# One-hot tiles compared in place on ScalarE from destinations spread by DMA, instead of TensorE transposes of the mask

## The chip, the cores and the metric

One core of a Trainium2 chip runs the whole program. The metric is device time in microseconds (us), the median of three runs. TensorE (PE) multiplies matrices, with its weight loads shown apart as PEld; VectorE (DVE), ScalarE (ACT) and GpSimd (POOL) work on elements; SyncE (SP) issues transfers. Each engine runs its own instruction stream in order and waits on semaphores.

## The reference

A graph transformer block on 6250 nodes of 256 features and 206,250 edges sorted by destination. Cut to what matters:

```python
xn = layernorm(x)
# graph attention: s, d are the edges' source and destination nodes
q = tanh(xn @ Wq + bq);  k = xn @ Wk + bk                 # 25 columns each
w = sum(q[s] * k[d], axis=1) / 5                           # a score for each edge
alpha = exp(w - segment_max(w, d)[d]) / segment_sum(...)   # softmax over the edges of a destination
gnn = segment_sum(alpha[:, None] * xn[s], d)
# linear attention over all nodes, feed-forward of 1024, two layer norms -> mix
x = x + gnn + mix
# top-2 of 8 experts (256 -> gelu -> 256) on layernorm(x), added to x
```

## The kernel before

Nodes are cut into 49 blocks of 128 destinations (`NB`). The edges of a block, sorted, are a run of 36 tiles of 128 edges (`CH`), handled as 6 groups of 6 (`NG`, `GT`); the program reads where each run starts from a small table that it works out at the start (`ctl`). An edge sits on a partition, and for every tile `j` two matrices are needed:

- the far mask `farm[:, par, j, :]`, edges on partitions and the block's nodes in the columns: 0 where the edge's destination is the node and -2^100 elsewhere. VectorE makes it (L1162). It serves the maximum over the edges (L1188) and, through an exponential on ScalarE (L642, stages w0 to w8 of four tiles each), the weights that TensorE aggregates with (L826, a0 to a8);
- the one-hot tile `onehot[:, j, :]`, nodes on partitions and edges in the columns: 1 where they meet. It serves TensorE to hand each edge its node's key (L799, stages k0 to k5) and at the end the maximum (L810, stage me).

The second is the first turned round. TensorE transposes six mask tiles into a bank (L788, stages t0 to t5, two banks in turn), and one ScalarE instruction per group brings them out as `mask / BIG + 1` (L629, stages e0 to e5). There is one `onehot` buffer: me of a block is the last reader of it, and e0 of the next block the first writer.

The set-up (0 to about 92 us) normalises the rows, makes queries and keys and stores them. Then comes the front (t, e, k, maximum) of block 0, order `AHEAD`, woven with 23 steps of the key-value sum of the linear attention ("+", L778 and L769), then the order `FIRST` with the other 28. From there the same step is repeated, 47 times, in the order `ORDER`: the aggregation of block s, the dense layers of block s-1, the last two expert pairs of block s-2 and the front of block s+1:

```python
ORDER = """xt t0 q qphi w0 y2 w1 e0 s2 att y3 w2 s3 a0 attT nb t1 k0 e1 w3 a1 o w4 t2 a2 w5 e2 a3 w6 a4 c x1T w7 t3
           e3 k1 f1a k2 f1b k3 f2a t4 f2b e4 a5 w8 a6 a7 a8 t5 e5 mg k4 xmT lg h0 rt h1 k5 h2 y0 cT mx h3 mt cb2 s0
           y1 s1 me""".split()
```

Every engine takes from this row the stages that it has a part in, in this order. q, att, o: attention of block s-1 (L882, L889, L902); attT, x1T, xmT: a transpose on TensorE (L868) that ScalarE brings out (L657); f1a, f1b, f2a, f2b: feed-forward (L913, L920, ScalarE L672); h0 to h3, y0 to y3: experts (L940, L847, ScalarE L686, with a table load ahead of h0 and one back after h3); mx, mt, me: the block's maximum (L1198, L805, L810). SP's own order in a step, by its lines: indices of the edges of block s+2 (L413, L414, after the exponent's bias of block s), the result (L478), keys and own rows (L450, L456), then inputs of the dense layers (L459, L462, L463). GpSimd gathers the rows of the edges' sources, 36 instructions a block (L542), each group as soon as the aggregation has freed its buffer.

## Time and profile before

| | us |
|---|---|
| median of 3 runs (lowest, highest) | 2642.49 (2639.51, 2645.24) |
| the profiled execution | 2642.09 |
| its span, first to last instruction | 2640.3 |

Busy time in the span: PE 2538.4 us (96%), PEld 2232.1 (85%), DVE 2096.9 (79%), POOL 1710.1 (65%), ACT 1449.0 (55%). The mean granted clock of TensorE is 0.994.

How to read it: a group row names the line of the kernel, the engine, the operation, what is written and read, its shape and its count. A timeline row has the start in us, the length of the merged run in us, and in brackets how long the engine sat idle before it and who released it. The profile counts two matmul instructions for each matmul of float32, so `x24` at L826 is twelve tiles. Neighbouring matmuls overlap in their pipeline: in the timeline their lengths overlap, in the chain of waits each piece holds only the time by which it moves the chain on. The second is what an instruction costs the engine.

### The profile page before, as it was taken

To read this page: it belongs to the slowest core of one execution; us is meant where nothing else is said; L and a number is where in the kernel's file an instruction comes from. 1 tells how busy PE (TensorE), PEld (TensorE's weight loads), DVE (VectorE), ACT (ScalarE), POOL (GpSimd) and SP (SyncE) were. 2 spreads that over 40 slices of the span, in tenths; PEclk is the share of its full clock that TensorE was granted. 3 is DMA by queue.
4 is the path that set the end of the run, shared out by engine and by line. 5 is a ranking of instruction groups with operands and counts; after the bars stand their busy time and mean duration, and the time that the engine had idled before them with its cause. 6 is when DMAs were issued, how large, how long until landed. Compare 5 with 4: busy or idle time off the path is not lost.

```text
span 2640.3 us, 60229 instructions
## 1 busy us (share of the span) xinstructions
PE 2538.4 (96%) x21564; PEld 2232.1 (85%) x21565; DVE 2096.9 (79%) x8538; ACT 1449.0 (55%) x4100; POOL 1710.1 (65%) x1779
## 2 busy tenths in 40 slices
PE   6788999999999999999999999999999999999997
PEld 6555888888888888888888888888888888888886
DVE  6545788888888888888888888888888888888864
ACT  5344655655555556556565555565565565555653
POOL 0473577677776776776776777777777767777600
PEclk9999999999999999999999999999999999999998
DMA  9773344444444444444444444444444444444500
GB/s 264 251 226 105 99 123 129 122 123 129 120 124 128 120 125 126 122 129 122 124 128 120 124 129 118 125 127 121 126 125 125 128 120 124 131 117 125 123 9 5
DMA packets 170895, 333.84 MB, mean 126 GB/s; under 512 B 55896, under 2 KB 112608, under 8 KB 170080
## 3 DMA queue, kind: packets, MB, share of 16 engines
q0 software_dynamic: 84768, 256.61, 36.3%
q1 hardware_dynamic: 77856, 58.48, 7.4%
...
## 4 chain that ended last, share of the span: by engine, by line
PE 90%; ACT 4%; DVE 3%; DMA 2%; issue 1%; SPq 0%; DVEq 0%; ACTq 0%
PE bank_agg L826 29%; PE bank_d L940 14%; PE bank_d L913 7%; PE bank_d L920 7%; PE bank_d L847 6%; PE bank_scores L799 4%; PE bank_t L788 4%; PE bank_agg L847 4%; PE bank_d L778 2%; PE bank_d L882 2%; PE bank_max L810 2%; PE bank_d L902 2%; ACT onehot_t L629 1%; PE bank_d L889 1%; PE bank_d L740 1%; DMA block_x<-xn_turned 1%
## 5 line engine op out<-in xcount | busy, mean ns | idle before, releaser
L542 POOL DMA_INDIRECT gathered_rows<-node_table,src_idx x1764 | 1704.4, 966 | 734.0 <-issue 553.4
L826 PE MATMUL bank_agg<-gathered_rows,weights 128*128 128x257 f32 x3528 | 806.6, 383 | 0.0
L826 PEld LDWEIGHTS bank_agg<-gathered_rows,weights 128*128 128x128 f32 x3528 | 664.3, 191 | 91.4 <-issue 2.4
L642 ACT ACTIVATE weights<-far_mask,exp_bias 128x128 f32<-128x128 bf16 x1764 | 554.4, 388 | 227.9 <-PE bank_agg L826 227.9
L1188 DVE SCALAR_TENSOR_TENSOR max_partial<-far_mask,scores,max_partial 128x128 f32<-128x128 bf16 x1470 | 409.5, 347 | 8.4
L629 ACT ACTIVATE onehot_t<-bank_t 128x768 bf16<-128x768 bf16 x294 | 234.9, 800 | 280.5 <-PE bank_t L788 280.5
L940 PE MATMUL bank_d<-xn_t,w_expert 128*128 128x128 f32 x3136 | 385.4, 279 | 0.0
L1162 DVE TENSOR_SCALAR far_mask<-iota_b,dst_local 128x128 bf16<-128x128 bf16 x1764 | 378.2, 266 | 5.5 <-DVE dst_local L1149 0.3
L940 PEld LDWEIGHTS bank_d<-xn_t,w_expert 128*128 128x128 f32 x3136 | 364.3, 193 | 6.6
L686 ACT ACTIVATE h_ff<-bank_d,col_vectors 128x128 f32<-128x128 f32 x588 | 162.9, 378 | 79.2 <-PE bank_d L940 78.6
L913 PE MATMUL bank_d<-xn_t,w_ff 128*128 128x128 f32 x1568 | 200.0, 281 | 0.9 <-ACT xn_t L657 0.9
L920 PE MATMUL bank_d<-w_ff,h_ff 128*128 128x256 f32 x784 | 191.4, 387 | 0.0
L847 PE MATMUL bank_d<-w_expert,h_ff 128*128 128x256 f32 x784 | 185.3, 379 | 0.0
L913 PEld LDWEIGHTS bank_d<-xn_t,w_ff 128*128 128x128 f32 x1568 | 183.8, 193 | 1.6 <-ACT xn_t L657 1.6
L799 PE MATMUL bank_scores<-block_keys,onehot_t 128*128 128x25 bf16 x5292 | 178.5, 174 | 0.0
L799 PEld LDWEIGHTS bank_scores<-block_keys,onehot_t 128*128 128x128 bf16 x5292 | 171.3, 96 | 8.1 <-issue 6.3
L788 PE MATMUL bank_t<-ident_b,far_mask 128*128 128x128 bf16 x1764 | 147.6, 220 | 20.9 <-DVE far_mask L1162 19.9
L788 PEld LDWEIGHTS bank_t<-ident_b,far_mask 128*128 128x128 bf16 x1764 | 119.6, 98 | 45.0 <-DVE far_mask L1162 23.4
L672 ACT ACTIVATE h_ff<-bank_d,col_vectors 128x128 f32<-128x128 f32 x392 | 112.0, 368 | 81.4 <-PE bank_d L913 81.4
L847 PEld LDWEIGHTS bank_d<-w_expert,h_ff 128*128 128x128 f32 x784 | 141.5, 190 | 15.2
L920 PEld LDWEIGHTS bank_d<-w_ff,h_ff 128*128 128x128 f32 x784 | 141.3, 190 | 15.3
L1264 DVE TENSOR_SCALAR ln_small<-ln_small 128x1 f32<-128x1 f32 x441 | 120.2, 273 | 11.0
...
## 6 DMA issues: line engine op xcount, KB each, us to landing
gathered_rows<-node_table,src_idx POOLq DMA_INDIRECT x1764, 3.1
own_rows<-node_table SPq DMA_DIRECT2D x49, 128.5 KB, 2.1
...
block_x<-xn_turned SPq DMA_DIRECT2D x49, 128.0 KB, 2.9
xn_t_loaded<-xn_turned SPq DMA_DIRECT2D x49, 128.0 KB, 2.2
block_x<-in_xpad SPq DMA_DIRECT2D x49, 128.0 KB, 2.9
block_x<-node_table SPq DMA_DIRECT2D x49, 128.0 KB, 3.2
out<-result SPq DMA_DIRECT2D x49, 128.0 KB, 2.6
```

The costliest lines, as they stand in the source:

```text
L542: nc.gpsimd.indirect_dma_start(out=rows[:, par, j, :], out_offset=None, in_=table, in_offset=bass.IndirectOffsetOnAxis(ap=src_i[:, place, ...
L629: nc.scalar.activation(onehot[:, g * GT:(g + 1) * GT, :], b_t[g % 2][:, :, :], ACT.Identity, bias=1.0, scale=1.0 / BIG).then_inc(G["oh"][0 ...
L642: ins = nc.scalar.activation(wgt[:, j % (RING * PT), :], farm[:, par, j, :], ACT.Exp, bias=ebias[:, par, j:j + 1])
L788: ins = pe.transpose(b_t[g % 2][:, j, :], farm[:, par, g * GT + j, :], identb[:, :])
L799: ins = pe.matmul(b_s[:, j * SM:(j + 1) * SM], onehot[:, g * GT + j, :], kcur[:, par, a * SM:(a + 1) * SM], start=(a == 0), stop=(a == 2))
L826: ins = pe.matmul(b_a[:, 0:AGG], wgt[:, j % (RING * PT), :], rows[:, par, j, 0:AGG], start=(j == 0), stop=(j == CH - 1))
L847: ins = pe.matmul(b_y[p][:, e * D:(e + 1) * D], hex_[p][:, e, m, :], s_e2[:, 2 * p + e, m, :], start=(m == 0), stop=(m == 1))
L913: ins = pe.matmul(b_d[1 + half][:, m % 4 * P:(m % 4 + 1) * P], s_w1[:, c, m * P:(m + 1) * P], xt[:, c, :], start=(c == 0), stop=(c == 1))
L920: ins = pe.matmul(b_d[0][:, 0:D], hff[:, m, :], s_w2[:, m, :], start=(m == 0), stop=(m == FC - 1))
L940: ins = pe.matmul(b_d[1 + p % 2][:, (2 * e + m) * P:(2 * e + m + 1) * P], s_e1[:, 2 * p + e, c, m * P:(m + 1) * P], xt[:, c, :], start=(c ...
L1162: return v.tensor_scalar(farm[:, par, j, :], iota_b[:, :], dloc[:, j:j + 1], -BIG, ALU.not_equal, ALU.mult)
L1188: ins = v.scalar_tensor_tensor(mx[:, k, :], farm[:, par, j, :], score[:, j:j + 1], mx[:, k, :], ALU.add, ALU.max)
```

## The change

- The program's start narrows all destinations to 16-bit integers on GpSimd and stores them as one row `dst_row` in memory.
- SP spreads the destinations of a block's 4608 edges over all 128 partitions: six DMAs of 128 x 768 16-bit numbers (192 KB each), straight into the memory of the `onehot` tiles that they will become (`spread_dst`). It waits for me of the block before.
- ScalarE turns them in place, two instructions a group: `|destination - node|`, with the partition's node as bias, then `relu(1 - that)`, after a semaphore that the first has finished.
- TensorE's transposes of the mask (t0 to t5) are gone from its stream. VectorE still makes the masks.
- At the start the node rows come by 4 loads instead of 7, three small VectorE operations make `node_id`, and a few semaphores are merged.

The core of the diff:

```diff
+        dst_row = nc.dram_tensor("dst_row", (1, NT * P), I16).ap()
+        spread = onehot[:, :, :].rearrange("p a b -> p (a b)").bitcast(I16)
+        node_id = sb("node_id", [P, NB])
-STATS = [(0,), (1, 2), (3, 4), (5, 6)]
-XW = NB // XC
+LOADS = [(0, 7), (7, 21), (21, 35), (35, NB)]
...
@@ sync
+            def spread_dst(s, G, extra=0):
+                lo = sp.value_load(ctl[0:1, bass.ds(s, 1)], min_val=0, max_val=EDGES // P)
+                for g in range(NG):
+                    edge = nc.s_assert_within((lo + (extra + g * GT)) * P, 0, (NT - GT) * P, skip_runtime_bounds_check_because=(
+                        "a chunk starts at one of its block's tiles, before the padding"))
+                    sp.dma_start(spread[:, g * GT * P:(g + 1) * GT * P],
+                                 dst_row[0:1, bass.ds(edge, GT * P)].broadcast_to([P, GT * P])).then_inc(G["dst"][g], 16)
...
             def step(s, par):
+                if s + 1 < NB:
+
+                    sp.wait_ge(M["me"][0], at(M["me"], s))
+                    spread_dst(s + 1, M)
                 if s + 2 < NB:
                     load(s + 2, par)
...
+            sp.wait_ge(s_d16_w, 16)
             further_chunks(sp, further, lambda b: sp.nop(), keys_and_state)
+            spread_dst(0, M)
             sp.wait_ge(f_ks, 16)
...
@@ gpsimd
+            pool.wait_ge(s_dn, 16)
+            nc.gpsimd.tensor_copy(dst16, dn[:, :, :].rearrange("p a b -> p (a b)")).then_inc(s_d16, 1)
+            pool.wait_ge(s_d16, 1)
+            pool.dma_start(dst_row.rearrange("a (p c) -> (a p) c", p=P), dst16).then_inc(s_d16_w, 16)
...
@@ scalar
-            def onehots(s, G, g):
-                act.wait_ge(G["tr"][0], at(G["tr"], s, g + 1))
-
-                nc.scalar.activation(onehot[:, g * GT:(g + 1) * GT, :], b_t[g % 2][:, :, :], ACT.Identity,
-                                     bias=1.0, scale=1.0 / BIG).then_inc(G["oh"][0], 1)
+            def onehots(s, G, g, node=None):
+                act.wait_ge(G["dst"][g], s * G["dst_landed"] + G["dst_landed"])
+                if node is not None:
+                    fence(act)
+                group = spread[:, g * GT * P:(g + 1) * GT * P]
+                gap = onehot[:, g * GT:(g + 1) * GT, :].rearrange("p a b -> p (a b)")
+                nc.scalar.activation(gap, group, ACT.Abs, bias=node_id[:, s:s + 1] if node is None else node).then_inc(G["gap"][0], 1)
+                act.wait_ge(G["gap"][0], at(G["gap"], s, g + 1))
+                nc.scalar.activation(gap, gap, ACT.Relu, bias=1.0, scale=-1.0).then_inc(G["oh"][0], 1)
...
@@ tensor
-            def turn_mask(s, par, G, g):
-                pe.wait_ge(G["far"][0], at(G["far"], s, g + 1))
-                if g >= 2:
-
-                    pe.wait_ge(G["oh"][0], at(G["oh"], s, g - 1))
-                for j in range(GT):
-                    ins = pe.transpose(b_t[g % 2][:, j, :], farm[:, par, g * GT + j, :], identb[:, :])
-                ins.then_inc(G["tr"][0], 1)
...
-                parts = {f"t{g}": (lambda g=g: turn_mask(f, par, M, g)) for g in range(NG)}
-                parts.update({f"k{g}": (lambda g=g: keys(f, par, M, g)) for g in range(1, NG)})
+                parts = {f"k{g}": (lambda g=g: keys(f, par, M, g)) for g in range(1, NG)}
...
@@ vector
+            v.tensor_scalar(cols[:, 7:8], coli[:, 0:1], 1.0 / P, None, ALU.mult)
+            v.tensor_scalar(node_id[:, :], i_up[:, 0:NB], float(P), float(-P), ALU.mult, ALU.add)
+            v.tensor_scalar(node_id[:, :], node_id[:, :], cols[:, 7:8], -1.0, ALU.add, ALU.mult)
```

How TensorE's stream stands in a repeated step, from the transpose before k0 to the second half of the feed-forward. Before:

```order
L868 MATMUL bank_d<-ident_f,attn 128x128 x2
L788 MATMUL bank_t<-ident_b,far_mask 128x128 x6
L799 MATMUL bank_scores<-block_keys,onehot_t 128x25 x18
L826 MATMUL bank_agg<-gathered_rows,weights 128x257 x4
L902 MATMUL bank_d<-w_mix_o,xn_t 128x256 x2
L788 MATMUL bank_t<-ident_b,far_mask 128x128 x6
L826 MATMUL bank_agg<-gathered_rows,weights 128x257 x12
L868 MATMUL bank_d<-ident_f,block_rows 128x128 x2
L788 MATMUL bank_t<-ident_b,far_mask 128x128 x6
L799 MATMUL bank_scores<-block_keys,onehot_t 128x25 x18
L913 MATMUL bank_d<-xn_t,w_ff 128x128 x8
```

And now the same stretch:

```order
L892 MATMUL bank_d<-ident_f,attn 128x128 x2
L824 MATMUL bank_scores<-block_keys,onehot_t 128x25 x18
L850 MATMUL bank_agg<-gathered_rows,weights 128x257 x4
L926 MATMUL bank_d<-w_mix_o,xn_t 128x256 x2
L850 MATMUL bank_agg<-gathered_rows,weights 128x257 x12
L892 MATMUL bank_d<-ident_f,block_rows 128x128 x2
L824 MATMUL bank_scores<-block_keys,onehot_t 128x25 x18
L937 MATMUL bank_d<-xn_t,w_ff 128x128 x8
```

The three blocks of six transposes in this stretch are gone (six in a step); nothing else has moved on TensorE. After x1T (the second `ident_f` row) only k1 now stands ahead of the feed-forward.

ScalarE between the weights w4 and w7 of a step, before (`bank_t` holds the transposed masks):

```order
L642 ACTIVATE weights<-far_mask,exp_bias 128x128 [waits m_weights_used]
L642 ACTIVATE weights<-far_mask,exp_bias 128x128 x3
L629 ACTIVATE onehot_t<-bank_t 128x768 [waits m_mask_transposed]
L642 ACTIVATE weights<-far_mask,exp_bias 128x128 [waits m_weights_used]
L642 ACTIVATE weights<-far_mask,exp_bias 128x128 x3
L657 ACTIVATE xn_t<-bank_d 128x256 [waits d_x1_transposed]
```

And now:

```order
L676 ACTIVATE weights<-far_mask,exp_bias 128x128 [waits m_weights_used]
L676 ACTIVATE weights<-far_mask,exp_bias 128x128 x3
L662 ACTIVATE onehot_t<-onehot_t,node_id 128x768 [waits m_dst_spread_2]
L664 ACTIVATE onehot_t<-onehot_t 128x768 [waits m_dst_compared]
L676 ACTIVATE weights<-far_mask,exp_bias 128x128 [waits m_weights_used]
L676 ACTIVATE weights<-far_mask,exp_bias 128x128 x3
L691 ACTIVATE xn_t<-bank_d 128x256 [waits d_x1_transposed]
```

Each one-hot group is two instructions instead of one, the second waiting for the first; the rest keeps its place.

SP at the start of a step, now (the last row of the step before stands first):

```order
L481 DMA block_x<-node_table 128x256
L427 TENSOR_LOAD control [waits m_shift_spread]
L427 ISA x2
L431 ISA
L431 DMA onehot_t<-dst_row 128x768
...
L431 DMA onehot_t<-dst_row 128x768
L420 TENSOR_LOAD control [waits m_exp_bias_ready]
L420 ISA x2
L423 REGISTER_ALU
L423 DMA src_idx<-in_src_t 128x36
L424 DMA dst_idx<-in_dst_t 128x36
```

Before, the load of `control` for the indices followed the first of these rows directly. The wait for me (`m_shift_spread`), another load and six DMAs now stand between.

## Rows read from the trace of the kernel before

**Rows 1.** The page: chain that ended last, share of the span by line

```profile
PE bank_agg L826 29%; PE bank_d L940 14%; PE bank_d L913 7%; PE bank_d L920 7%; PE bank_d L847 6%; PE bank_scores L799 4%; PE bank_t L788 4%; PE bank_agg L847 4%; PE bank_d L778 2%; PE bank_d L882 2%; PE bank_max L810 2%; PE bank_d L902 2%; ACT onehot_t L629 1%; PE bank_d L889 1%; PE bank_d L740 1%; DMA block_x<-xn_turned 1%
```

**Rows 2.** Windows: stretch, its length, busy of each engine, clock, DMA share, GB/s

```profile
92.00:170.00 78.00, 62.77 (x357) 34.43 (x357) 41.15 (x140) 29.37 (x74) 57.35 (x60) 0.98 0.82 272
170.00:265.00 95.00, 84.84 (x477) 53.08 (x478) 49.26 (x182) 44.02 (x123) 46.09 (x48) 0.96 0.42 116
1300.00:1350.00 50.00, 49.45 (x457) 44.47 (x454) 41.46 (x171) 29.16 (x85) 36.09 (x38) 1.00 0.46 124
1381.00:1383.00 2.00, 1.96 (x11) 1.40 (x9) 0.61 (x3) 1.71 (x7) 1.58 (x2) 1.00 0.89 235
```

**Rows 3.** Timeline of TensorE: a5 to a8 in two steps that follow each other

```profile
1309.01 7.10 PE L826 MATMUL bank_agg<-gathered_rows,weights 128*128 128x257 f32 x32
1357.46 7.10 PE L826 MATMUL bank_agg<-gathered_rows,weights 128*128 128x257 f32 x32
```

**Rows 4.** Chain of waits, pieces in order: start, us, what

```profile
1307.05 0.34 PE bank_t L788 x6
...
1331.47 0.36 PE bank_t L788 x6
...
1342.79 5.26 PE bank_agg L826 x24
```

**Rows 5.** Timeline of ScalarE and TensorE around x1T (a2 to f1a)

```profile
1344.61 1.28 ACT L642 ACTIVATE weights<-far_mask,exp_bias 128x128 f32<-128x128 bf16 x4 [1.71 <-PE bank_agg L826]
1345.80 0.78 ACT L629 ACTIVATE onehot_t<-bank_t 128x768 bf16<-128x768 bf16 x1
1346.49 1.26 ACT L642 ACTIVATE weights<-far_mask,exp_bias 128x128 f32<-128x128 bf16 x4
1348.30 0.38 ACT L657 ACTIVATE xn_t<-bank_d 128x256 f32<-128x256 f32 x1 [0.54 <-PE bank_d L868]
1348.89 2.03 PE L913 MATMUL bank_d<-xn_t,w_ff 128*128 128x128 f32 x16
```

**Rows 6.** The page: the group of the weights on ScalarE, mean ns of one

```profile
L642 ACT ACTIVATE weights<-far_mask,exp_bias 128x128 f32<-128x128 bf16 x1764 | 554.4, 388 | 227.9 <-PE bank_agg L826 227.9
```

**Rows 7.** Timeline: gelu of h0 and h1, and h2 on TensorE

```profile
1321.06 2.18 ACT L686 ACTIVATE h_ff<-bank_d,col_vectors 128x128 f32<-128x128 f32 x8
1322.26 2.05 PE L940 MATMUL bank_d<-xn_t,w_expert 128*128 128x128 f32 x16
```

**Rows 8.** Timeline of SP around the start of a step, two steps; and ScalarE's e0

```profile
1331.30 1.29 SPq L462 DMA_DIRECT2D block_x<-in_xpad  x1
...
1336.22 0.79 ACT L629 ACTIVATE onehot_t<-bank_t 128x768 bf16<-128x768 bf16 x1
...
1380.23 0.49 SPq L463 DMA_DIRECT2D block_x<-node_table  x1
1381.56 0.34 SPq L413 DMA_DIRECT2D src_idx<-in_src_t  x1
```

**Rows 9.** The page: DMA issues, KB each, median us from issue to landing

```profile
own_rows<-node_table SPq DMA_DIRECT2D x49, 128.5 KB, 2.1
block_x<-node_table SPq DMA_DIRECT2D x49, 128.0 KB, 3.2
gathered_rows<-tile_range SPq DMA_DIRECT2D x2, 832.0 KB, 10.9
```

**Rows 10.** Timeline of GpSimd: the first gather of a block

```profile
1342.37 0.94 POOL L542 DMA_INDIRECT gathered_rows<-node_table,src_idx  x1 [2.94 <-PE bank_agg L826]
```

**Rows 11.** Waits of TensorE from 170 to 290 us: total, times, longest

```profile
PE bank_t L788 <- DVE far_mask L1162: 7.9, 6, 4.2
```

**Rows 12.** Chain of waits after an idle stretch of TensorE, and a later one

```profile
172.49 0.77 PE bank_t L788 x6
173.27 3.20 PE bank_agg L826 x8
...
178.63 1.73 PE bank_agg L826 x8
```

78 lines of the change are left out of this document (41 added, 37 removed).

## The prediction

> **What bounds the kernel now.** I read the chain of waits by line first [rows 1]. It runs through TensorE's lines nearly everywhere, and the transposes of the mask (bank_t L788) hold 4% of the span, some 106 us. The windows come next [rows 2]: from 1300 to 1350 us TensorE is busy for 49.45 of 50 us at full clock, VectorE for 41.46, GpSimd for 36.09, ScalarE for 29.16. The timeline gives the period of the repeated step: a5 to a8 start at 1309.01 and at 1357.46, 48.45 us apart [rows 3]; 47 such steps make 2277 of the 2640 us. In them TensorE's instructions follow each other almost without a gap, so what leaves its stream counts in full, until another engine's result is late. That is what has to be worked out, since ScalarE gets more to do and a transfer is added in front of it.
>
> **What the transposes give back.** A group of six takes 0.34 us of the chain, the one after me 0.36 [rows 4]. Six groups: 5 x 0.34 + 0.36 = 2.06 us a step. (The length of the merged runs would say 0.50 each; it counts the pipeline twice.) At most 47 x 2.06 = 97 us.
>
> **What the one-hot groups cost ScalarE.** Before, e2 starts at 1345.80 and w6 at 1346.49, so a group takes 0.69 us of its stream [rows 5]. Now there are two instructions over 768 columns. An evacuation of 256 columns takes 0.38 us and one of 768 takes 0.78 [rows 5]: 0.8 ns a column. The first new one has a column as bias; the weights have that too, at 128 columns and 388 ns [rows 6], so 0.388 + 640 x 0.0008 = 0.90 us. The second, without such a column, takes 0.79 or so. The second must wait until the first is over (I take 0.04 us, between 0 and 0.1), and 0.1 us overlaps with what follows. Together 1.63 us, or 0.94 more a group and 5.6 more a step; ScalarE then works some 34 of 47 us. Its mean load is no bound, its place in the order can be. Bounds for an operand that the trace doesn't show on this engine (16-bit integers): a group at 1.4 to 1.9 us.
>
> *At x1T.* The weights w5 can't start before a2 has freed their buffer (1344.61, idle 1.71 us until PE L826); then come e2, w6 and the evacuation of x1T, for which ScalarE was free 0.54 us early, at 1347.76 [rows 5]. With 0.94 us more in e2 it is free at 1348.70, with the overlap 1348.61, and the evacuation ends at 1348.99. TensorE, with t3 gone between x1T and k1, wants to start f1a at 1348.89 - 0.34 = 1348.55 and can at about 1349.02 [rows 5]. Loss 0.47 us a step: t3's gain is gone and 0.13 more. With a group at 1.4 us it is 0.24, at 1.9 it is 0.74.
>
> *At h2.* From f2b's end to the gelu of h0 VectorE and ScalarE do not depend on t5: two layer norms, the merge and k4's scores, then the router's maximum, all queued behind each other, then exponential and table load. Four of the eight gelu instructions are over after about 1.15 of their 2.18 us, at 1322.2, and h2, which overwrites their bank, starts at 1322.26 [rows 7]. It can't start earlier, so t5's 0.34 us is turned into a wait there. Bounds: 0.2 to 0.34 lost. The early e5 helps the evacuation of xmT, but that ends in the same wait.
>
> The other groups (t0, t1, t2, t4) I count in full. After t0 the path q, ScalarE, VectorE, attention moves as a whole. f1a's evacuation now stands behind the longer e3 and comes 0.8 us late, but f2a needs it only after k2, f1b and k3.
>
> **What the spread costs.** SP must wait for me, which ends at 1331.47, or 1379.92 one period on [rows 3, 4]. SP is issuing the dense inputs then and is free at 1380.72; from there to an index issue with the same load of a start value took 0.84 us (1381.56) [rows 8]. So the first group's DMA goes out 1.6 us after me. A load of 128 KB lands in 3.2 us (median) or 2.1 [rows 9]. Mine has 192 KB and queues behind three others, when the DMA share is 0.89 at 235 GB/s [rows 2]; I take 3.4, so the data is there 5.0 us after me. e0 started 4.75 us after me (1336.22) [rows 8], and without t0 wants to at 4.39. It is 0.6 us late. How much of that is covered: from e0 to w5 lie 8.39 us, in which three weight groups (1.19 each), two one-hot groups (0.69) and one evacuation (0.38) fill 5.33, so 3.06 are idle; two longer groups take 1.88 and the missing t1 and t2 take 0.68, and 0.5 us is left [rows 5, 8]. So 0.1 us shows in an ordinary step. In some steps SP is held longer: L462 took 1.29 us at 1331.30, where one period on it was over by 1380.23 [rows 8]; of 14 steps that I looked at 3 were like that, and add 0.8 each. Mean exposure 0.1 + 0.17, taken as 0.25 us. The later groups are asked for only every few us and follow at under 1.3 us each. Bounds: 0 with the landing of 2.1; with that of the broadcast of the tile ranges, 10.9 us [rows 9], 7.6 us a step.
>
> The Trainium skill, "DMA: Bandwidth & Descriptors", section "Rules for kernel authors", speaks against this change: issue a DMA early and wait for it late, so that its fixed cost lies beside work. Here it can't be issued before me, since the buffer is read until then, and its first use follows within 5 us. The page's fixed cost of about 2.0 us, as an estimate, would put the data at 3.6 us after me plus the time of the bytes, under e0's 4.39, and the loss at 0; the rows above say more, and the sum goes by them.
>
> What stands behind on SP, the indices for block s+2, goes out about 3 us later and behind 1.2 MB. The gather that needs it starts at 1342.37, 10.9 us after me, having waited 2.94 us for the aggregation [rows 10]; it may start a us late. GpSimd's work is 48.45 - 2.94 = 45.5 us a step against a new step of 47.5, and rows are gathered a whole step ahead of their use, so this costs nothing.
>
> **The rest.** Fronts 0 and 1 stand outside the 47 steps. From 170 to 290 us TensorE waits 7.9 us, in 6 waits, for masks that it only transposes [rows 11]; these go, with 2 us of transposes. But the key-value chain through VectorE and ScalarE is as long as before, so I take 6 us of gain. From 92 to 170 us the DMA share is 0.82 at 272 GB/s [rows 2], and 1.2 MB more at that rate is 4 us; half of it, 2 us, is taken as lost. The set-up's four loads, the narrowing on GpSimd (which waits for the block ranges anyway) and three small VectorE instructions: between -1 and +2, taken as 0.
>
> **The sum.** 2.06 - 0.47 - 0.34 - 0.25 = 1.00 us a step, times 47 is 47; plus 6 - 2 = 4; so 51 us off. The profiled execution took 2642.1 us (its span 2640.3 and 1.8 around it), which is the median of the runs to 0.4 us. Forecast 2591 us.
>
> **Rivals.**
> *A, nearly all is gained:* the ScalarE pair is near 1.4 us, other waits are absorbed further on. For it: ScalarE is idle for 42% of a step. Against: the waits at x1T and h2 had almost nothing left in the trace. 47 x 1.9 + 8 = 97 off: 2545 us.
> *B, the spread lands late, slower than before:* the place is e0 at the start of each step, and through ScalarE's queue x1T. Each us of landing beyond 3.3 costs one; from 1.25 us of exposure a step, a landing at 4.5 us, the change loses. At 5.5 us, exposure is 2.1 instead of 0.25: +0.9 a step, 2642 + 42 - 4 = 2680. If it stops TensorE for 2 us, its clock follows: after waits at the masks the eight aggregations took 3.20 us, where 1.73 is normal [rows 12], and 1.5 us a step more is 2750. For it: the queue is at 0.89 at that moment, 128 rows read the same 1536 bytes, and the only broadcast with a landing took 10.9. Against: that was four times as much in a full queue.
> *C, GpSimd becomes the bound:* 45.5 us leave 2 us. If the added traffic lengthens its instructions by 6%, the step is 48.2 and the time 2630. Against: per instruction it took 57.35/60 = 0.96 us at a DMA share of 0.82 and 36.09/38 = 0.95 at 0.46 [rows 2].
>
> **How the numbers follow.** Forecast's case 0.64 (its own range 2568 to 2614), A 0.12, B 0.12, C and a gain under 15 us from other waits 0.12. The range for 8 in 10 is 2554 to 2628. Runs of this kernel tell 0.2%, 5 us, from no change: faster 0.83, the same 0.05, slower 0.12.
>
> **What would show it.** In the changed profile: a step of 47.4 us; no bank_t in the chain; x1T's evacuation starting right after w6 and TensorE idle about 0.5 us before f1a until ScalarE; a wait of 0.3 us before h2 until the gelu; e0 waiting for a DMA in some steps, by less than 1 us; the ScalarE pair at 0.90 and 0.79 us; the spread landing in 3 to 3.5 us; GpSimd's wait for the aggregation shorter than 2.94. I am wrong if the landing is above 4.5 us, if the pair takes over 2 us, or if VectorE's scores hold TensorE at k1 to k3.

## The result, and the profile after

The changed kernel takes 2625.25 us (median of 4 runs, 2624.57 to 2632.1) against 2642.86 us (4 runs, 2639.51 to 2645.24) on the same chip: ratio 0.994, 95% interval 0.992 to 0.996. It is 17.6 us faster. The forecast was 51 us faster, 2591 us, so about a third of the gain came.

The execution that was profiled took 2632.1 us, 7 us above the others of the changed kernel; all that follows from its trace carries these 7 us. Its span is 2630.3 us. The heads of its page, in the order of the page: busy time of each engine; the chain that ended last, by engine and by line; groups of instructions (busy us, mean ns | idle before, and what ended it); DMA landing.

```profile
PE 2459.8 (94%) x19800; PEld 2142.3 (81%) x19801; DVE 2099.4 (80%) x8541; ACT 1703.8 (65%) x4394; POOL 1712.3 (65%) x1781
PE 35%; ACT 26%; DVE 23%; DMA 9%; SPq 4%; issue 3%; DVEq 0%; ACTq 0%
ACT weights L676 10%; DMA onehot_t<-dst_row 8%; PE bank_d L964 7%; PE bank_d L937 7%; PE bank_d L944 7%; ACT onehot_t L662 5%; ACT onehot_t L664 4%; PE bank_d L871 3%; DVE ln_small L1288 3%; DVE max_partial L1212 3%; PE bank_d L812 2%; ACT L720 2%; PE bank_agg L850 2%; ACT h_ff L720 2%; DVE ln_small L1289 2%
L662 ACT ACTIVATE onehot_t<-onehot_t,node_id 128x768 bf16<-128x768 int16 x294 | 272.8, 928 | 91.6 <-DMA onehot_t<-dst_row 91.6
L664 ACT ACTIVATE onehot_t<-onehot_t 128x768 bf16<-128x768 bf16 x294 | 247.9, 843 | 9.3
L937 PE MATMUL bank_d<-xn_t,w_ff 128*128 128x128 f32 x1568 | 201.6, 282 | 25.3 <-ACT xn_t L691 25.3
L824 PE MATMUL bank_scores<-block_keys,onehot_t 128*128 128x25 bf16 x5292 | 177.6, 174 | 38.4 <-ACT onehot_t L664 38.1
onehot_t<-dst_row SPq DMA_DIRECT2D x294, 192.0 KB, 4.2
```

Against [rows 1]: bank_t is gone, and the aggregation, which held 29% of the chain, holds 2%. A transfer now stands second, with 8%. ScalarE's weights, which stand behind it in ScalarE's queue, come first: the chain has moved from TensorE's stream to "transfer, then ScalarE's queue". The group L662 shows it from the other side: before 294 instructions it waited 91.6 us, all of it for this transfer; 71.0 us of it come in the repeated steps, once in each, before e0. (The landing of 4.2 is a median over all six transfers of a block. Only the first is waited for, and below "landing" means that one.) TensorE in turn waits 38.1 us for one-hots and 25.3 us for x1T.

The windows (length, busy us and count of PE, PEld, DVE, ACT, POOL, clock, DMA share, GB/s) answer to [rows 2]:

```profile
1300.00:1350.00 50.00, 48.52 (x403) 43.05 (x402) 41.83 (x173) 32.80 (x85) 36.74 (x39) 1.00 0.53 149
1040.00:1048.00 8.00, 6.07 (x38) 5.20 (x39) 3.85 (x20) 7.19 (x17) 2.13 (x3) 0.79 0.44 155
1042.00:1044.00 2.00, 2.00 (x22) 1.72 (x23) 1.33 (x6) 2.00 (x6) 0.00 (x0) 0.50 0.73 251
```

TensorE has 0.93 us less work in 50 us and more holes. The second row is a bad moment: TensorE busy for 6.07 of 8 us, at a granted clock of 0.79. The third, inside it, shows what that mean is made of: 0.50, the lower level of 1.2 GHz, granted from 1041.8 to 1045.2, and 2.4 GHz for the rest.

**The repeated step.** I take a step from one merge into the residual on VectorE (before L1345, after L1369) to the next. Of the 48 steps so bounded, the last two are short, as the work runs out; the other 46 are the same stretch in every kernel below. Before, they were 48.45 to 48.53 us, mean 48.47. After, they scatter from 47.33 to 51.27, mean 48.33. So a step gained 0.14 us in the profiled execution, 6.4 us in all; the first merge comes 3.1 us earlier (291.3 to 288.2), the last two steps are 0.8 longer and the tail 1.3 shorter, which makes the 10.0 us between 2642.1 and 2632.1. The unprofiled runs gained 7 more. A step 1.00 us shorter was forecast, from this mean 47.47.

**An ordinary late step in the chain of waits** (start, us, what):

```profile
1321.98 0.49 DVE block_rows L1298
1322.49 0.33 SPq L477
1322.86 0.49 SPq L480
1323.39 0.43 SPq L481
1323.88 0.27 SPq L427
1324.59 3.97 DMA onehot_t<-dst_row
1328.58 0.94 ACT onehot_t L662
1329.54 0.85 ACT onehot_t L664
...
1339.90 0.28 ACT xn_t L691
1340.22 2.05 PE bank_d L937 x16
```

Read it from the top. VectorE's L1298 releases the buffer of the dense inputs; SP issues their three loads (L477, L480, L481), then reads the destination offset into a register (L427), then issues the spread at 1324.59. The data is there 3.97 us later. From 1328.58 ScalarE runs without a gap through one-hots, weights and two evacuations to x1T at 1339.90, and f1a starts on TensorE right behind. me (L835) had ended at 1323.03: the wait for me is not what holds the spread, SP's own queue is. Where e0 is later, x1T and the step are later by the same amount: with e0 5.44 us after me a step took 47.60, with 6.50 it took 48.64 and with 7.37 it took 49.53. In nearly every step the length is e0 plus 42.15 us. Three steps are longer than that, by 1.2 to 1.5 us, and they are the three in which the granted clock fell to 0.50, each time for 3.4 us: together they cost some 4 us, 0.09 of the 1.23 us a step that are priced below.

One of the three, with e0 7.8 us after me (51.20 us), in the chain:

```profile
1032.02 0.75 SPq L480
...
1034.33 5.63 DMA onehot_t<-dst_row
```

One load took 0.75 us to issue in place of 0.43, the landing was 5.63 us, and TensorE stood before k0:

```profile
1041.93 0.64 PE L824 MATMUL bank_scores<-block_keys,onehot_t 128*128 128x25 bf16 x18 [2.55 <-ACT onehot_t L664]
```

The clock falls just before that stop of 2.55 us ends, as the windows above show. Five of the 46 steps had e0 more than 7 us after me, and in three of them the clock fell: with e0 7.02, 7.74 and 7.80, not with 7.37 and 7.73.

### The profile page after: what moved, and what is told of

Same layout as the page of the kernel before. It is cut to its first block, busy times and chain, and to the rows that moved or that the text cites. A ratio compares the mean times of both kernels' runs of the same rounds, so it can differ in the third digit from the quotient of the medians.

```text
span 2630.3 us, 57829 instructions
## 1 busy us (share of the span) xinstructions
PE 2459.8 (94%) x19800; PEld 2142.3 (81%) x19801; DVE 2099.4 (80%) x8541; ACT 1703.8 (65%) x4394; POOL 1712.3 (65%) x1781
## 4 chain that ended last, share of the span: by engine, by line
PE 35%; ACT 26%; DVE 23%; DMA 9%; SPq 4%; issue 3%; DVEq 0%; ACTq 0%
ACT weights L676 10%; DMA onehot_t<-dst_row 8%; PE bank_d L964 7%; PE bank_d L937 7%; PE bank_d L944 7%; ACT onehot_t L662 5%; ACT onehot_t L664 4%; PE bank_d L871 3%; DVE ln_small L1288 3%; DVE max_partial L1212 3%; PE bank_d L812 2%; ACT L720 2%; PE bank_agg L850 2%; ACT h_ff L720 2%; DVE ln_small L1289 2%
## 5 line engine op out<-in xcount | busy, mean ns | idle before, releaser
L676 ACT ACTIVATE weights<-far_mask,exp_bias 128x128 f32<-128x128 bf16 x1764 | 544.4, 387 | 146.0 <-PE bank_agg L850 146.0
L662 ACT ACTIVATE onehot_t<-onehot_t,node_id 128x768 bf16<-128x768 int16 x294 | 272.8, 928 | 91.6 <-DMA onehot_t<-dst_row 91.6
L664 ACT ACTIVATE onehot_t<-onehot_t 128x768 bf16<-128x768 bf16 x294 | 247.9, 843 | 9.3
L824 PEld LDWEIGHTS bank_scores<-block_keys,onehot_t 128*128 128x128 bf16 x5292 | 173.4, 96 | 64.1 <-issue 54.7
L937 PE MATMUL bank_d<-xn_t,w_ff 128*128 128x128 f32 x1568 | 201.6, 282 | 25.3 <-ACT xn_t L691 25.3
L824 PE MATMUL bank_scores<-block_keys,onehot_t 128*128 128x25 bf16 x5292 | 177.6, 174 | 38.4 <-ACT onehot_t L664 38.1
L944 PE MATMUL bank_d<-w_ff,h_ff 128*128 128x256 f32 x784 | 181.1, 384 | 0.0
L691 ACT ACTIVATE xn_t<-bank_d 128x256 f32<-128x256 f32 x147 | 54.2, 369 | 166.0 <-PE bank_d L892 166.0
L944 PEld LDWEIGHTS bank_d<-w_ff,h_ff 128*128 128x128 f32 x784 | 145.0, 190 | 17.7
```

Of the source, the lines that this page charges most:

```text
L662: nc.scalar.activation(gap, group, ACT.Abs, bias=node_id[:, s:s + 1] if node is None else node).then_inc(G["gap"][0], 1)
L664: nc.scalar.activation(gap, gap, ACT.Relu, bias=1.0, scale=-1.0).then_inc(G["oh"][0], 1)
L676: ins = nc.scalar.activation(wgt[:, j % (RING * PT), :], farm[:, par, j, :], ACT.Exp, bias=ebias[:, par, j:j + 1])
L824: ins = pe.matmul(b_s[:, j * SM:(j + 1) * SM], onehot[:, g * GT + j, :], kcur[:, par, a * SM:(a + 1) * SM], start=(a == 0), stop=(a == 2))
L937: ins = pe.matmul(b_d[1 + half][:, m % 4 * P:(m % 4 + 1) * P], s_w1[:, c, m * P:(m + 1) * P], xt[:, c, :], start=(c == 0), stop=(c == 1))
L944: ins = pe.matmul(b_d[0][:, 0:D], hff[:, m, :], s_w2[:, m, :], start=(m == 0), stop=(m == FC - 1))
```

## The experiments

Each was timed beside the kernel before, whose medians there were 2642.5, 2643.28, 2644.13 and 2643.22. "Issue" is the start of the first spread transfer, "e0" that of the first one-hot instruction, both as means of the repeated steps counted from the end of me. "Waits" counts the steps, of 46, in which e0 waited for the transfer. "Landing" is the mean from issue to arrival over all 46; where e0 waits, it starts 0.02 us after the arrival. x10's trace does not tell the arrival, only that e0 started 3.36 us after the issue on the mean. Where e0 waits for nothing it starts 4.45 us after me.

| kernel | time, us | ratio, 95% | step | issue | e0 | waits | landing |
|---|---|---|---|---|---|---|---|
| after | 2625.25 | 0.994 [0.992, 0.996] | 48.33 | 1.70 | 6.08 | 46 | 4.36 |
| x1_loads_after | 2575.98 | 0.9749 [0.9733, 0.9766] | 47.13 | 0.76 | 4.60 | 11 | 3.67 |
| x2_early | 2575.47 | 0.9744 [0.9728, 0.9761] | 47.10 | 0.19 | 4.45 | 0 | 3.60 |
| x3_distinct | 2601.38 | 0.985 [0.9834, 0.9867] | 47.61 | 1.55 | 5.42 | 44 | 3.84 |
| x4_e2_later | 2665.89 | 1.0083 [1.0066, 1.01] | 49.06 | 1.63 | 6.37 | 46 | 4.72 |
| x6_reorder | 2561.1 | 0.9681 [0.9665, 0.9697] | 46.76 | 0.19 | 4.45 | 0 | 3.60 |
| x7_delay | 2582.39 | 0.9771 [0.9754, 0.9787] | 47.22 | 1.33 | 5.01 | 41 | 3.66 |
| x8_one_act | 2557.68 | 0.9675 [0.9659, 0.9692] | 46.75 | 0.19 | 4.45 | 0 | 3.53 |
| x9_turns | 2650.03 | 1.0028 [1.0019, 1.0038] | 48.67 | 0.19 | 4.75 | 0 | 3.52 |
| x10_delay_distinct | 2572.97 | 0.9737 [0.9721, 0.9753] | 47.12 | 1.16 | 4.52 | 5 | at most 3.36 |
| x11_early_only | 2616.09 | 0.99 [0.9883, 0.9916] | 48.06 | 1.62 | 5.90 | 46 | 4.25 |
| x12_ahead_of_loads | 2613.69 | 0.9887 [0.987, 0.9903] | 48.02 | 1.10 | 5.85 | 45 | 4.73 |

**x1_loads_after.** SP's dense loads of a step move behind its spread and index transfers.

```diff
             def step(s, par):
                 if s + 1 < NB:
                     sp.wait_ge(M["me"][0], at(M["me"], s))
                     spread_dst(s + 1, M)
                 if s + 2 < NB:
                     load(s + 2, par)
+                if s >= 2:
+                    sp.wait_ge(d_eu[0], at(d_eu, s - 2, 1))
+                    load_xt(s, par)
+                    load_x(s, par)
...
-                if 1 <= s < NB - 1:
-                    sp.wait_ge(d_eu[0], at(d_eu, s - 1, 1))
-                    load_xt(s + 1, 1 - par)
-                    load_x(s + 1, 1 - par)
```

> The changed kernel, but SP issues the three 128 KB loads of the dense inputs of a block in the next step, behind the six spread DMAs and the indices, instead of just ahead of them. Theory Q (the spread lands late because it is issued late and queues behind those loads): first spread DMA 0.8 us after me instead of 1.5, landing 3.0 to 3.4 us instead of 4.2, e0 no longer waiting for it more than 0.2 us, step 47.1 to 47.3 us instead of 48.3 on average, no steps over 49, time 2570 to 2580. Rival R (one 1536-byte row read 128 times is slow by itself): landing stays at 4 us or more; e0 still waits 0.3 us or more, step 47.3 to 47.6. Rival S (the double ScalarE work is what costs, the lateness of the data is hidden): no change, 2625.

Measured 2575.98 us, 49 less than after. Nothing of ScalarE's or TensorE's work has changed, so these 49 us were the transfer's lateness. Two things changed at once: the issue is 0.93 us earlier, since SP is not busy with the loads, and the landing, 3.67, is 0.69 us shorter. It lies between the 3.0 to 3.4 of theory Q and the 4 or more of rival R. The SP timeline has the spread first and the loads behind it:

```profile
1298.03 2.96 SPq L431 DMA_DIRECT2D onehot_t<-dst_row  x6
...
1302.62 0.42 SPq L477 DMA_DIRECT2D xn_t_loaded<-xn_turned  x1
1303.09 0.42 SPq L480 DMA_DIRECT2D block_x<-in_xpad  x1
1303.55 0.43 SPq L481 DMA_DIRECT2D block_x<-node_table  x1
```

**x2_early.** As x1, and the offset is read into its register before SP waits for me.

```diff
-            def spread_dst(s, G, extra=0):
+            def spread_dst(s, G, extra=0, free=None):
                 lo = sp.value_load(ctl[0:1, bass.ds(s, 1)], min_val=0, max_val=EDGES // P)
+                if free is not None:
+                    sp.wait_ge(M["me"][0], at(M["me"], free))
...
-                    sp.wait_ge(M["me"][0], at(M["me"], s))
-                    spread_dst(s + 1, M)
+                    spread_dst(s + 1, M, free=s)
```

> As x1_loads_after, and the load of the block's start value stands ahead of the wait for me, so that the first spread DMA goes out some 0.1 us after me. Theory Q: the data is there before e0 wants it; if x1 is already fully covered nothing more is gained (within 3 us of x1), if x1 leaves a wait, it is gone here. Rival R: each 0.6 us of earlier issue shows, so up to 0.5 us a step or 20 us better than x1. Rival S: 2625.

Measured 2575.47 us, step 47.08 to 47.28. The issue is 0.58 us earlier than in x1 and buys nothing more, since in x1 the data was already in time in 35 of 46 steps. (The second transfer of a block, with the first ahead of it, lands after 4.85 us, the first after 3.60.) What is left is the wait at x1T, and a small one at h2. First the groups in the page of x2; none of the 20.6 us is waited in the 46 steps:

```profile
L661 ACT ACTIVATE onehot_t<-onehot_t,node_id 128x768 bf16<-128x768 int16 x294 | 272.0, 925 | 20.6 <-DMA onehot_t<-dst_row 20.6
L936 PE MATMUL bank_d<-xn_t,w_ff 128*128 128x128 f32 x1568 | 202.2, 283 | 18.8 <-ACT xn_t L690 18.8
```

Then its timeline of ScalarE (start, us, what, and the idle time before with what ended it):

```profile
1309.78 1.28 ACT L675 ACTIVATE weights<-far_mask,exp_bias 128x128 f32<-128x128 bf16 x4 [0.40 <-PE bank_agg L849]
1310.96 0.92 ACT L661 ACTIVATE onehot_t<-onehot_t,node_id 128x768 bf16<-128x768 int16 x1
1311.91 0.84 ACT L663 ACTIVATE onehot_t<-onehot_t 128x768 bf16<-128x768 bf16 x1
1312.66 1.26 ACT L675 ACTIVATE weights<-far_mask,exp_bias 128x128 f32<-128x128 bf16 x4
1313.83 0.36 ACT L690 ACTIVATE xn_t<-bank_d 128x256 f32<-128x256 f32 x1
```

And that of TensorE:

```profile
1313.26 0.60 PE L823 MATMUL bank_scores<-block_keys,onehot_t 128*128 128x25 bf16 x18
1314.25 2.05 PE L936 MATMUL bank_d<-xn_t,w_ff 128*128 128x128 f32 x16 [0.38 <-ACT xn_t L690]
```

This is the place of [rows 5]: ScalarE starts w5 when a2 frees its buffer, then e2, w6 and x1T follow each other, and TensorE waits. The 0.38 us in brackets start where the overlapping k1 ends; counted from start to start, k1 holds 0.46 us of the stream where f1a follows at once (before: 1348.43 to 1348.89), and here f1a comes 0.98 us after it on the mean. With 0.02 that f1a loses at its own start, the wait costs 0.54 us a step. A one-hot pair holds ScalarE for 12.66 - 10.96 = 1.70 us.

**x3_distinct.** After, with the spread transfers reading 128 different rows (of the padded features) instead of one row 128 times; the one-hots are then meaningless, the bytes and instructions the same.

```diff
                     sp.dma_start(spread[:, g * GT * P:(g + 1) * GT * P],
-                                 dst_row[0:1, bass.ds(edge, GT * P)].broadcast_to([P, GT * P])).then_inc(G["dst"][g], 16)
+                                 dst_row[0:1, bass.ds(edge, GT * P)].broadcast_to([P, GT * P]) if not isinstance(s, int) else
+                                 xpad.rearrange("a b -> (a b)").bitcast(I16)[(s * NG + g) % 32 * P * GT * P:((s * NG + g) % 32 + 1) * P * GT * P].rearrange("(p c) -> p c", p=P)).then_inc(G["dst"][g], 16)
```

> The changed kernel, but the spread DMAs of the 49 first chunks read 128 different rows of 1536 bytes from the node inputs instead of one row for all partitions; sizes, counts, waits and places unchanged. The one-hot tiles are then made of other numbers, so keys and shifts are not the block's. Theory Q: landing stays at 3.9 to 4.3 us and the time at 2620 to 2630. Rival R: landing falls to 3.2 us or less and the step by 0.8 us, time 2585 to 2595.

Measured 2601.38 us, landing 3.84 instead of 4.36, between what theory Q and rival R expected. In the profiled executions reading one row 128 times costs 0.5 us of landing. These two executions lie 7 us above and 8 us below the medians of their kernels; the medians are 24 us apart, 0.52 us a step, where the profiled steps are 0.72 apart, so 0.3 to 0.5 is what can be said. Distinct rows behind the same loads are still late.

**x4_e2_later.** After, with e2 behind x1T: this should free x1T of the longer pair.

```diff
-ORDER = """xt t0 q qphi w0 y2 w1 e0 s2 att y3 w2 s3 a0 attT nb t1 k0 e1 w3 a1 o w4 t2 a2 w5 e2 a3 w6 a4 c x1T w7 t3
+ORDER = """xt t0 q qphi w0 y2 w1 e0 s2 att y3 w2 s3 a0 attT nb t1 k0 e1 w3 a1 o w4 t2 a2 w5 a3 w6 a4 c x1T e2 w7 t3
```

> The changed kernel with one stage moved in the order: e2 stands behind x1T instead of behind w5, so that the evacuation that the feed-forward waits for has 1.7 us less of ScalarE's work ahead. Theory Q with the path that I read in the trace (from the late e0 ScalarE works without a gap up to x1T, so lateness goes one for one into the step): x1T comes 1.7 us earlier, TensorE no longer waits at f1a; what is left are the waits at k0 where e0 starts later than 5.6 us after me; step 46.6 to 47.0, time 2555 to 2575. Rival P (only the 0.47 us that I had predicted at x1T is to be had there, the lateness costs elsewhere): 2600 to 2608. Rival: e2 later holds back k2 or e3 and nothing is gained, 2620 or more.

Slower than before, 2665.89 us, where theory Q expected 2555 to 2575. Most of the wait at f1a is gone, but others are in its place; the page of x4:

```profile
L824 PE MATMUL bank_scores<-block_keys,onehot_t 128*128 128x25 bf16 x5292 | 177.9, 174 | 60.6 <-ACT onehot_t L664 60.6
L937 PE MATMUL bank_d<-xn_t,w_ff 128*128 128x128 f32 x1568 | 201.1, 282 | 2.5 <-ACT xn_t L691 0.9
L944 PE MATMUL bank_d<-w_ff,h_ff 128*128 128x256 f32 x784 | 182.1, 385 | 19.5 <-ACT h_ff L706 19.5
```

Two pairs (e2, e3) now stand between x1T and the evacuation of f1a, and f2a (L944) waits for it; k3 (in L824) waits for e3 too. Counted from start to start on TensorE, against after: f1a 0.49 us a step earlier, k3 0.36 and f2a 0.59 later, and k0 0.29 later, as e0 is. Together that is 0.75, the 0.73 by which the step grew but for 0.02. Why the landing grew to 4.72, and e0 came 0.3 later with it, the trace does not tell me.

**x6_reorder.** x2, and ScalarE's longer pairs put where it waits: e2 ahead of w5 (which waits for a2), w6 behind x1T, w7 behind f1a.

```diff
-ORDER = """xt t0 q qphi w0 y2 w1 e0 s2 att y3 w2 s3 a0 attT nb t1 k0 e1 w3 a1 o w4 t2 a2 w5 e2 a3 w6 a4 c x1T w7 t3
-           e3 k1 f1a k2 f1b k3 f2a t4 f2b e4 a5 w8 a6 a7 a8 t5 e5 mg k4 xmT lg h0 rt h1 k5 h2 y0 cT mx h3 mt cb2 s0
+ORDER = """xt t0 q qphi w0 y2 w1 e0 s2 att y3 w2 s3 a0 attT nb t1 k0 e1 w3 a1 o w4 t2 a2 e2 w5 a3 a4 c x1T w6 t3
+           e3 k1 f1a w7 k2 f1b k3 f2a t4 f2b e4 a5 w8 a6 a7 a8 t5 e5 mg k4 xmT lg h0 rt h1 k5 h2 y0 cT mx h3 mt cb2 s0
```

> x2_early with three stages of ScalarE put elsewhere in the order: e2 ahead of w5 (into the stretch where ScalarE waits for a2), w6 behind x1T, w7 behind f1a. None of w5 to w8 is needed before f2b is over. If the wait at f1a (0.4 to 0.5 us a step in x2_early) is what ScalarE's doubled work costs once the data is in time: the wait goes, step 46.6 to 46.7 us instead of 47.1, time 2550 to 2558. Rival: it only moves, as in x4_e2_later (which waited for the relu of f1a at f2a), step 47.0 to 47.2, 2570 to 2580. Rival: with TensorE earlier, VectorE's scores or GpSimd's gathers hold it, 46.9 or so.

2561.1 us, 3.2% under the kernel before and the fastest complete version; the step of 46.76 is 0.1 above what was expected. The page of x6 puts 0.9 us of waiting in all down to x1T:

```profile
L936 PE MATMUL bank_d<-xn_t,w_ff 128*128 128x128 f32 x1568 | 202.0, 283 | 2.5 <-ACT xn_t L690 0.9
```

But a wait under 0.15 us is not listed there, and k1 overlaps f1a. The timeline has it:

```profile
1309.13 0.60 PE L823 MATMUL bank_scores<-block_keys,onehot_t 128*128 128x25 bf16 x18
1309.77 2.05 PE L936 MATMUL bank_d<-xn_t,w_ff 128*128 128x128 f32 x16
```

From start to start it is 0.64 us on the mean, 0.98 in x2 and 0.46 before. So the order took 0.34 us a step (47.10 - 46.76) off the wait of 0.54 at x1T, and 0.20 is left. ScalarE has no part in that: the evacuation starts when the transposes are done, after ScalarE has been idle for 1.2 us, and f1a starts 0.05 us after it ends. What is left is x1T's own way, transpose, evacuation, f1a, with k1 alone to fill it since t3 is gone.

**x8_one_act.** x2 with one ScalarE instruction a group (its one-hots are all zero), to price the second one.

```diff
-                nc.scalar.activation(gap, group, ACT.Abs, bias=node_id[:, s:s + 1] if node is None else node).then_inc(G["gap"][0], 1)
-                act.wait_ge(G["gap"][0], at(G["gap"], s, g + 1))
-                nc.scalar.activation(gap, gap, ACT.Relu, bias=1.0, scale=-1.0).then_inc(G["oh"][0], 1)
+                nc.scalar.activation(gap, group, ACT.Relu, bias=node_id[:, s:s + 1] if node is None else node, scale=-1.0).then_inc(G["oh"][0], 1)
```

> x2_early with one ScalarE instruction a group instead of two (a relu from the 16-bit numbers, with the column as bias; the one-hot tiles are then all zero, so keys and shifts are zero). It takes away 0.85 to 0.95 us a group. If ScalarE's second instruction costs only the wait at f1a: step 46.6 us, time 2550 to 2556. If the wait at h2 or VectorE's chain is bound to ScalarE too, more: 46.2. If ScalarE's work is hidden: 47.1, 2575.

2557.68 us, step 46.75: 0.35 us less than x2 and the same as x6. The six extra instructions of a step, 0.84 us each, cost it 0.35 us, all at x1T, and none once the order is right. From k1's start to f1a's is 0.64 us here too, so the 0.20 that x6 has left does not come from ScalarE's load.

**x9_turns.** x2 with the 36 transposes of a block put back on TensorE in the repeated steps, their result unused.

```diff
-                parts = {f"k{g}": (lambda g=g: keys(f, par, M, g)) for g in range(1, NG)}
+                parts = {f"t{g}": (lambda g=g: turn_mask(f, par, M, g)) for g in range(NG)} if f >= 2 else {}
+                parts.update({f"k{g}": (lambda g=g: keys(f, par, M, g)) for g in range(1, NG)})
```

> x2_early with TensorE's 36 transposes of the mask put back at their old places for all repeated steps; nobody reads them. If t3 and t5 had only filled time in which TensorE would wait anyway (before f1a and before h2): the step grows by t0, t1, t2 and t4 alone, 1.4 us, to 48.4 or 48.5, the step of the kernel before, and the time to 2638 to 2644. Rival: all six cost their 2.06 us: step 49.15, time 2672. Rival: the data is then later or earlier in relation and other waits change, between 48.6 and 49.

2650.03 us, step 48.67: 1.57 us more than x2, not 2.06. That is the third case's 48.6 to 49. With transposes in the stream 0.34 of the wait at f1a is filled, and all of h2's 0.19. Against x6, which waits at h2 and as long at f1a as x9 does, they cost 1.91, and with the 0.19 at h2 2.10. The step is still 0.20 longer than before's 48.47; by the landmarks it is f1a, which starts 39.87 us after the merge instead of 39.69.

**x7_delay.** x1 with one register load more ahead of the spread: the issue comes late as in after, but with the dense loads behind it.

```diff
                     sp.wait_ge(M["me"][0], at(M["me"], s))
+                    sp.value_load(ctl[0:1, bass.ds(s, 1)], min_val=0, max_val=EDGES // P)
                     spread_dst(s + 1, M)
```

> x1_loads_after with one more load of a start value (0.7 us) between the wait for me and the spread, so that the first DMA goes out 1.5 us after me, as in the changed kernel, but with no loads of 128 KB ahead of it. If the queue behind those loads makes the landing late: the wait at e0 stays small, landing 3.6 us, e0 at 5.0 to 5.2 us after me, step 47.2 to 47.4, time 2578 to 2590. If only the time of issue counts: e0 at 6 us, step 48.2, time 2615 to 2625 as in the changed kernel.

2582.39 us; the landing is 3.66, 0.70 under after's 4.36, at an issue 0.37 us earlier. So a late issue alone does not make the landing long; having the loads ahead does.

**x10_delay_distinct.** x7 with x3's distinct rows.

```diff
                     sp.wait_ge(M["me"][0], at(M["me"], s))
+                    sp.value_load(ctl[0:1, bass.ds(s, 1)], min_val=0, max_val=EDGES // P)
                     spread_dst(s + 1, M)
...
-                                 dst_row[0:1, bass.ds(edge, GT * P)].broadcast_to([P, GT * P])).then_inc(G["dst"][g], 16)
+                                 dst_row[0:1, bass.ds(edge, GT * P)].broadcast_to([P, GT * P]) if not isinstance(s, int) else
+                                 xpad.rearrange("a b -> (a b)").bitcast(I16)[(s * NG + g) % 32 * P * GT * P:((s * NG + g) % 32 + 1) * P * GT * P].rearrange("(p c) -> p c", p=P)).then_inc(G["dst"][g], 16)
```

> This kernel is x7_delay with the six spread transfers reading 128 different rows of the padded feature table in place of one row of destinations 128 times; the one-hots, and so the result, are then meaningless, the instructions and byte counts are the same. x7_delay issued the first spread transfer 1.31 us after me, with SP's dense loads behind it, and its landing was 3.72 us; after (dense loads ahead) 4.38, and after with distinct rows 3.9. Theory A (two causes that add: the queue behind the dense loads, about 0.65 us, and reading one row 128 times, about 0.5 us): landing about 3.2 us, e0 4.5 to 4.6 us after me, step 47.1, about 2576 us. Rival B (reading one row is slow only while the dense loads run beside it, so the two causes are one): landing stays at 3.7, step 47.2, about 2582 us as x7_delay.

2572.97 us. e0 starts at 4.52 with an issue at 1.16, so the data is there after 3.36 us on the mean at most, and e0 waited in only 5 steps, in x7 in 41. Rival B falls: also without the loads ahead one row read 128 times takes at least 0.3 us longer (3.66 against 3.36 or less). Since 3.36 is only an upper bound, it stays open whether the two causes add exactly.

**x11_early_only.** After with the register load ahead of the wait for me, the dense loads staying ahead.

```diff
-            def spread_dst(s, G, extra=0):
+            def spread_dst(s, G, extra=0, free=None):
                 lo = sp.value_load(ctl[0:1, bass.ds(s, 1)], min_val=0, max_val=EDGES // P)
+                if free is not None:
+                    sp.wait_ge(M["me"][0], at(M["me"], free))
...
-                    sp.wait_ge(M["me"][0], at(M["me"], s))
-                    spread_dst(s + 1, M)
+                    spread_dst(s + 1, M, free=s)
```

> This kernel is after with SP's load of the destination offset into its register put ahead of the wait for me; the dense loads x_t, x_row of the step stay ahead of the spread transfers. The first spread transfer should go out about 0.8 us after me in place of 1.5. Theory A (the place in the queue behind the dense loads costs landing time): landing stays 4.3 to 4.4 us, e0 about 5.3 us after me, step 47.5 to 47.6, 2590 to 2598 us. Rival B (only the moment of issue counts, the queue costs nothing): landing 3.7, e0 about 4.6, step 47.1, about 2576 us as x1_loads_after, which issued at 0.75.

The edit failed as an experiment. The issue stayed at 1.62: the register load still stands behind SP's three loads, and SP is busy with those until 0.75 us after me, so the wait for me never held it. The time fell by 9 us all the same. By the trace e0 is 0.18 us earlier, 0.07 by the issue and 0.11 by the landing, and 46 x 0.18 is 8 us; why the landing is shorter is open. So 0.1 us of landing between two kernels need not mean anything.

**x12_ahead_of_loads.** The register load goes ahead of the dense loads, one step early.

```diff
                 if 1 <= s < NB - 1:
+                    if s + 2 < NB:
+                        held[s + 2] = sp.value_load(ctl[0:1, bass.ds(s + 2, 1)], min_val=0, max_val=EDGES // P)
                     sp.wait_ge(d_eu[0], at(d_eu, s - 1, 1))
                     load_xt(s + 1, 1 - par)
                     load_x(s + 1, 1 - par)
```

> This kernel is after with SP's load of the destination offset into its register put ahead of the three dense loads of the step before (x_t, x_row), and so ahead of the wait for their release; the dense loads still stand ahead of the spread transfers in the queue. x11_early_only had left it between the dense loads and the spread transfers, where SP was busy with the loads until 0.75 us after me, so its issue did not move (1.50 us). Here the first spread transfer should go out 0.9 to 1.0 us after me, 0.2 later than in x1_loads_after, with the dense loads just ahead of it. Theory A (the queue behind the dense loads costs about 0.6 us of landing): landing 4.2 to 4.4 us, e0 5.2 to 5.4 us after me, step 47.4 to 47.6, 2585 to 2600 us. Rival B (only the moment of issue counts): landing 3.7, e0 about 4.65, step 47.15, about 2577 us.

Now the issue did move, from 1.70 to 1.10, and e0 came only 0.23 earlier: the landing grew from 4.36 to 4.73, and the time is 2613.69 us, worse than either theory's. SP's timeline:

```profile
1318.91 0.33 SPq L480 DMA_DIRECT2D xn_t_loaded<-xn_turned  x1
1319.28 0.43 SPq L483 DMA_DIRECT2D block_x<-in_xpad  x1
1319.75 0.43 SPq L484 DMA_DIRECT2D block_x<-node_table  x1
1320.37 2.97 SPq L432 DMA_DIRECT2D onehot_t<-dst_row  x6
```

And the same transfer in the chain of waits:

```profile
1320.37 4.62 DMA onehot_t<-dst_row
```

Set beside x1: the first spread goes out at nearly the same moment (1.10 and 0.76 after me), once with three loads of 128 KB just ahead of it and once with them behind, and it lands after 4.73 us and after 3.67. The loads ahead are worth 1.06 us of landing, more than theory A's 0.6. Rival B, that only the moment of issue counts, falls. No run puts the loads on another engine's queue, so it is not shown whether their place in SP's queue matters or only that they are on their way at the same time.

## Why the prediction was wrong, by its own steps

**The step that failed: the landing of the spread, "I take 3.4".** Everything ahead of it in that term held. The issue was forecast at 1.6 us after me and came at 1.5 in most steps, 1.70 on the mean; e0 was to want its data at 4.39 and starts at 4.45 where nothing is missing; of the lateness beyond that, 0.5 us was to be covered, and it was (the step is e0 plus 42.15 us, so x2's 47.10 is left at an e0 of 4.95). But the landing was 4.36 us, not 3.4. The price of it is the difference between the profiled step of after and that of x2, in which only the transfer's lateness is taken away: 48.33 - 47.10 = 1.23 us a step, where the sum had 0.25. That is 0.98 x 46 = 45 us of the profiled execution. By the prediction's own rule it comes out so: e0 at 6.08, 1.69 after 4.39, less the cover of 0.5, is 1.19; some 0.09 of the measured 1.23 are the three falls of the clock.

The 3.4 was taken from the nearest row, the 128 KB load that lands in 3.2 us [rows 9], with 0.2 for the bytes and the queue. The queue got its price inside these 0.2, and the one row read 128 times stood in rival B alone. The runs price both: standing behind the three dense loads costs 0.70 (x7 against after) to 1.06 (x12 against x1), and reading one row 128 times 0.3 to 0.5 (x3, x10). Without either the data is there in 3.36 us at most (x10), so 3.4 is about what this transfer needs with distinct rows and nothing ahead of it.

The Trainium skill, "DMA: Bandwidth & Descriptors", section "Rules for kernel authors", asks that a DMA be issued early and waited for late. By the fixed cost of about 2.0 us on the same page of the Trainium skill, which its section "Anatomy of one DMA — SWDGE (gpsimd) path" fits to transfers issued from GpSimd, the loss was to be 0. The rule's direction holds here: 49 us gained in x1 by nothing but an earlier place among SP's issues. The figure doesn't carry to this transfer, which SP issues: a landing of 4.36 us in after, and 3.60 in x2. The prediction said that the transfer "can't be issued before me" and stopped there; between me and the issue lay 1.5 us that could be had.

**Rival B named the mechanism and its threshold.** It put the place at e0, the way through ScalarE's queue to x1T, one us for each us of landing, and the break-even at an exposure of 1.25 us or a landing of 4.5. The profiled execution had 1.23 and 4.36, and gained 0.14 us a step. Its clock term appears in three steps only, at 1.2 to 1.5 us each. Its own price, 5.5 us of landing, did not come, and the kernel is not slower, so the case that came is a point between the forecast and B, inside the forecast's range of 2554 to 2628 by 3 us.

**The transposes, 2.06 us a step.** Right, 2.10 measured. From start to start on TensorE, before against x2, t0 held 0.31 us, t1, t3 and t5 0.34 each, t2 and t4 0.39 each (with what they cost the aggregation and f2b around them; t3 is read from before alone, as x2 waits at its place). x9 gives the same 2.10.

**x1T, 0.47 lost.** Right in mechanism, place and neighbours; 0.54 measured. The 0.07 is the pair, which holds ScalarE for 1.70 us and not 1.63. What the prediction did not see is that 0.20 of it is no matter of ScalarE's load: x6 and x8 take away 0.34 and no more. So its bound of 0.24 for a group at 1.4 us was near the least that can be lost there.

**h2, 0.34 lost.** The wait on the gelu is there, but 0.19 us long; 0.15 of t5's 0.34 came through. k5 and h2 before (h2 is in [rows 7]), and then in x2:

```profile
1321.75 0.61 PE L799 MATMUL bank_scores<-block_keys,onehot_t 128*128 128x25 bf16 x18
```

```profile
1334.85 0.60 PE L823 MATMUL bank_scores<-block_keys,onehot_t 128*128 128x25 bf16 x18
1335.58 2.05 PE L963 MATMUL bank_d<-xn_t,w_expert 128*128 128x128 f32 x16
```

From start to start it was 0.51 us and is 0.70 on the mean. The reason: the gelu itself starts 0.15 us earlier, since the stretch from the merge to the router's maximum on VectorE took 9.84 us instead of 9.99. The prediction said that this path does not depend on t5. It did: VectorE's products of block s+1 stand in it, ahead of the router's maximum, and waited for k4's scores, which stood behind t5. The timelines of VectorE, before and then after:

```profile
1316.38 0.48 DVE L1229 SCALAR_TENSOR_TENSOR aggregate<-own_rows,softmax_cols,bank_agg 128x257 f32<-128x257 f32 x1
1316.92 0.32 DVE L1176 TENSOR_TENSOR score_products<-bank_scores,gathered_rows 128x150 f32<-128x150 f32 x1
```

```profile
1308.10 0.48 DVE L1253 SCALAR_TENSOR_TENSOR aggregate<-own_rows,softmax_cols,bank_agg 128x257 f32<-128x257 f32 x1
1308.49 0.30 DVE L1200 TENSOR_TENSOR score_products<-bank_scores,gathered_rows 128x150 f32<-128x150 f32 x1
```

0.54 us from one start to the next has become 0.39.

**Sum of these.** Measured, the step without lateness is 48.47 - 2.10 + 0.54 + 0.19 = 47.10, x2's; the prediction's is 47.22. The three small misses, 0.04 and 0.15 in the kernel's favour and 0.07 against it, are worth 0.12 us a step in its favour, the late spread 0.98 against it: 47.47 - 0.12 + 0.98 = 48.33.

**Fronts, 4 us gained.** All that lies outside the 46 steps gained 3.6 us, 3.1 of them before the first merge. In the other variants that merge came 1.3 to 8.4 us earlier, with nothing changed there that would explain it, so this is right within a scatter of some 3 us.

**GpSimd, nothing.** Right, rival C did not come. But its wait changed hands: it now waits for the indices, which SP issues behind the spread, and the trace has no wait of TensorE or VectorE for a gather in the repeated steps. The row of GpSimd's timeline that answers to [rows 10]:

```profile
1333.75 0.94 POOL L572 DMA_INDIRECT gathered_rows<-node_table,src_idx  x1 [1.99 <-DMA dst_idx<-in_dst_t]
```

**Rival A** had nearly all of the gain by other waits absorbing the rest. No run of the change as it is shows that; x6 gets 82 of its 97 us, but by mending the lateness and most of the wait at x1T.

**What stays open.** Whether the loads delay the spread by their place in SP's queue or by being on their way beside it. Why the landing varies so much from step to step (e0 from 5.2 to 7.8 us after me in after, hardly at all in x10), why it grew in x4, and the 9 us of x11.
